# Two residual blocks on one core: the first expert steps reordered, the stacked tile filled by batch, both expert weights centred as two row tiles

### What does this kernel compute?

```python
x = x + _L0_conv_ref(_ln_c(x), Wqkv, bqkv, Wout, bout, 8)     # q k^T over tokens, softmax, times v
t = _to_tokens(x)                                             # (B, S, D), S = 1024, D = 64
t = t + _L0_ffn_ref(_ln_t(t), Wr, br, W1, b1, W2, b2, gamma, beta)

# in _L0_ffn_ref, E = 8 experts, F = 128, K = 2:
logits = jnp.mean(x, axis=1) @ Wr + br
routing_weights = jax.nn.softmax(logits, axis=-1)
expected_loads = routing_weights.sum(axis=0) * (N / B)
scale = jnp.where(expected_loads > capacity, capacity / expected_loads, 1.0)
routing_weights = jax.nn.softmax(routing_weights * scale, axis=-1)
top_w, top_i = jax.lax.top_k(rw_tok, K)                       # rw_tok: the same row for every token
top_w = jax.nn.softmax(top_w, axis=-1)
h = jax.nn.gelu(jnp.einsum('nd,edf->enf', xf, W1) + b1[:, None, :], approximate=False)
y = jnp.einsum('enf,efd->end', h, W2) + b2[:, None, :]
out = jnp.einsum('ne,end->nd', w_dense, y).reshape(B, S, D)
out = _layer_norm(out + x, gamma, beta)
```

### What does the change do?

W1 and W2 are loaded in four transfers so that each fills all 128 partitions; each is centred as two row tiles (upper and lower 64 partitions), W1 in one call and W2 where the second half of W1 was centred. ScalarE evacuates both earlier. The stacked tile of pair 0 is copied in two parts, one for each batch. VectorE makes UF of pair 2 before that of batch (1, 1), and UF of pair 3 after the biases; it gives the indices in three parts. TensorE drops six keep-awake matmuls, and does `down(1)` before `up(2)` and `spread2(3)`. Not shown in the diff: renamed semaphores (`s["uf"]` becomes one semaphore for each batch, `s_uf[i]`), the declarations, and the waits in `spread2` that follow from the new names.

```diff
@@ -189,7 +189,7 @@
         ps_aw = pB[:, 0:HALF]
         ps_b1, ps_mt, ps_cb = ps_p1, ps_vb, [q[:, 388:392] for q in small_bank]
         ps_w1 = [pM[:, :], pB[:, HALF:N]]
-        ps_w2 = pB[:, HALF:N]
+        ps_w2 = [pM[:, 0:HALF // 2], pB[:, HALF:HALF + HALF // 2]]
         ps_st, ps_sc = pM, [pS, pB]
 
         ps_rt3 = [q[0:3 * G2, 0:P // 2].bitcast(BF16) for q in (pS, pS, pS, pB)]
@@ -241,13 +242,20 @@
                     sp.dma_start(X[0:C, p, b * HALF:(b + 1) * HALF],
                                  x_cha[b * C:(b + 1) * C, p, 0:HALF]).then_inc(s_x[p], 16)
 
-            for p in range(NP):
+            for b in range(2):
+                cols = slice(b * HALF, (b + 1) * HALF)
+                for half, src, done in ((0, HI, s["hi"]), (1, LO, s["lo"])):
+                    sp.wait_ge(done, b + 1)
+                    for h in range(2):
+                        sp.dma_start(ST[half * C:(half + 1) * C, b, h * HALF:(h + 1) * HALF],
+                                     src[h * C:(h + 1) * C, 0, cols]).then_inc(s_st[b], 16)
+            for p in range(1, NP):
                 for half, src, done in ((0, HI, s["hi"]), (1, LO, s["lo"])):
                     sp.wait_ge(done, 2 * p + 2)
                     for h in range(2):
                         sp.dma_start(ST[half * C:(half + 1) * C, 2 * p:2 * p + 2, h * HALF:(h + 1) * HALF],
                                      src[h * C:(h + 1) * C, p, :].rearrange("c (b n) -> c b n", b=2)
-                                     ).then_inc(s_st[p], 16)
+                                     ).then_inc(s_st[p + 1], 16)
             for p in range(NP):
                 for b in range(2):
                     sp.wait_ge(s_fin[2 * p + b], 1)
@@ -263,7 +271,10 @@
             for p in range(2):
                 act.dma_start(XT[:, p, HALF:N], x_tok[:, p, HALF:N]).then_inc(s_xh[p][1], 16)
             act.dma_start(cst[:, :], consts).then_inc(s_cst, 16)
-            act.dma_start(w12_sb[:, :], w12).then_inc(s_w12, 16)
+            for part, done in ((0, s_w1), (1, s_w2)):
+                for h in range(2):
+                    act.dma_start(w12_sb[h * C:(h + 1) * C, part * HALF:(part + 1) * HALF],
+                                  w12[part * C:(part + 1) * C, h * HALF:(h + 1) * HALF]).then_inc(done, 16)
             act.dma_start(cstb[:, :], constb).then_inc(s_cstb, 16)
             for p in range(NP):
                 for b in range(2):
@@ -333,6 +344,7 @@
             split_w1(0)
             evac_gram(0)
             evac_u(0)
+            split_w1(1)
             evac_u(1)
             evac_u(2)
             softmax_exp(0)
@@ -341,13 +353,13 @@
             evac_b1(0)
             evac_mt(0)
             softmax_exp(1)
-            split_w1(1)
+            act.wait_ge(s["w2p"], 1)
+            for h in range(2):
+                nc.scalar.copy(w2c[:, h * HALF // 2:(h + 1) * HALF // 2], ps_w2[h]).then_inc(s["w2v"], 1)
             evac_b1(1)
             evac_mt(1)
             for p in range(NP):
                 evac_scores(p)
-            act.wait_ge(s["w2p"], 1)
-            nc.scalar.copy(w2c[:, :], ps_w2).then_inc(s["w2v"], 1)
             round_hi(0, 0)
             act.wait_ge(s["rx1"], 1)
             nc.scalar.activation(rout[:, 2, :], rout[:, 1, :], ACT.Exp).then_inc(s["rexp1"], 1)
@@ -461,7 +473,7 @@
                 nc.gpsimd.tensor_copy(w1g[:, p % 2, k, b, :, :], w1hl[:, bass.ds(expert, 1), :, :]).then_inc(s["w1g"], 1)
 
             def load_experts(p):
-                pool.wait_ge(s["top"], 2)
+                pool.wait_ge(s["top"], min(p + 1, 3))
                 experts = [[load_expert(p, k, b) for b in range(2)] for k in range(TOP)]
                 for k in range(TOP):
                     for b in range(2):
@@ -487,6 +499,7 @@
             pool.wait_ge(s["brzz"], 1)
             nc.gpsimd.tensor_copy(brz[:, :].rearrange("p (b k e) -> p b k e", b=4, e=E)[:, :, 0, :],
                                   w("br").unsqueeze(1).broadcast_to([P, 4, E])).then_inc(s["brz"], 1)
+            pool.wait_ge(s["a_sb"], 1)
             low_w1(0)
             low_w1(1)
             low(0, 0)
@@ -494,7 +507,7 @@
             pool.wait_ge(s["top"], 1)
             pool.wait_ge(s["w1h"], 2)
             pool.wait_ge(s["w1l"], 2)
-            pool.wait_ge(s["w2v"], 1)
+            pool.wait_ge(s["w2v"], 2)
             experts = [[0, 0], [0, 0]]
             for b in range(2):
                 experts[1][b] = load_expert(0, 1, b)
@@ -504,8 +517,9 @@
             low(1, 0)
             pool.wait_ge(s["wkd"], 1)
             gather_w2(0, experts)
+            experts = load_experts(1)
             low(1, 1)
-            gather_w2(1, load_experts(1))
+            gather_w2(1, experts)
             for p in range(2, NP):
                 low(p, 0)
                 low(p, 1)
@@ -771,18 +785,19 @@
             nc.vector.scalar_tensor_tensor(out=rsm[:, 6, :], in0=rx[:, 1, B * E:], scalar=1.0, in1=rsm[:, 2, :],
                                            op0=ALU.subtract, op1=ALU.mult).then_inc(s["rx3"], 1)
 
+            normal2(2, 0)
             dve.wait_ge(s["half_tanh"], 1)
             nc.vector.tensor_scalar(wk[:, :, 0], rsm[:, 7, :], -0.5, 0.5, ALU.mult, ALU.add)
             nc.vector.tensor_scalar(wk[:, :, 1], rsm[:, 7, :], 0.5, 0.5, ALU.mult, ALU.add).then_inc(s["wkd"], 1)
 
+            normal2(2, 1)
+            indices(2)
+            indices(3).then_inc(s["top"], 1)
             normal2(1, 1)
-            for i in range(2, B):
+            for i in range(4, B):
                 last = indices(i)
             last.then_inc(s["top"], 1)
-            for p in range(2, NP):
-                for b in range(2):
-                    normal2(p, b)
-            dve.wait_ge(s["top"], 2)
+            dve.wait_ge(s["top"], 3)
             dve.wait_ge(s["iota"], E)
             for k in range(TOP):
                 last = nc.vector.tensor_copy(i8f[:, k, :], i8[:, :, k])
@@ -806,6 +821,8 @@
             link(nc.vector.tensor_tensor(be(hb[:, 0, :]), be(hb[:, 2, :]),
                                          b2c[:, :].unsqueeze(1).broadcast_to([P, B, E]), ALU.mult))
             nc.vector.reduce_sum(c2[:, :], be(hb[:, 0, :]), AX_X).then_inc(s["c2d"], 1)
+            normal2(3, 0)
+            normal2(3, 1)
             dve.wait_ge(s["c2d"], 1)
 
             def evac_z(p):
@@ -955,8 +972,7 @@
                 pe.wait_ge(s["t"], 2 * p + 2)
                 if p == 0:
                     pe.wait_ge(s["wrd"], 2)
-                    pe.wait_ge(s["w1h"], 1)
-                    pe.wait_ge(s["w1f"], 1)
+                    pe.wait_ge(s["w2v"], 2)
                 else:
                     pe.wait_ge(s["sr"], p)
                 for q in range(4):
@@ -1035,17 +1051,22 @@
                     pe.wait_ge(s["vv"], 2 * p + h)
                 spread(rb3[p][h], h * CH // 2, CH // 2, p).then_inc(s["rb3"], 1)
 
-            def centre_w1(h):
-                pe.wait_ge(s_w12, 16)
-                mm(ps_w1[h], cf("cend", 0, C), w12_sb[0:C, h * HALF:(h + 1) * HALF], start=True,
-                   stop=True).then_inc(s["w1p"], 1)
+            def centre_w1():
+
+                pe.wait_ge(s_w1, 32)
+                pe.wait_ge(s["wcv"], 1)
+                for h in range(2):
+                    mm(ps_w1[h], half(cf("cend"), h), half(w12_sb[:, 0:HALF], h), start=True,
+                       stop=True).then_inc(s["w1p"], 1)
 
             def centre_w2():
+                pe.wait_ge(s_w2, 32)
                 pe.wait_ge(s["w1h"], 2)
                 pe.wait_ge(s["w1f"], 2)
-                for e in range(E):
-                    last = mm(ps_w2[:, e * C:(e + 1) * C], w12_sb[C:P, e * F:(e + 1) * F], cf("cend", C, P)[:, 0:C],
-                              start=True, stop=True)
+                for e in range(E // 2):
+                    for h in range(2):
+                        last = mm(ps_w2[h][:, e * C:(e + 1) * C], half(w12_sb[:, HALF + e * F:HALF + (e + 1) * F], h),
+                                  half(cf("cend"), h)[:, 0:C], start=True, stop=True)
                 last.then_inc(s["w2p"], 1)
 
             def warm_up(n):
@@ -1053,11 +1074,6 @@
                 pe.wait_ge(s["wz"], 1)
                 for _ in range(n):
                     mm(pM[:, :], wz[:, 0:P], wz[:, :], start=True, stop=True)
-
-            def keep_awake(n):
-
-                for _ in range(n):
-                    mm(pB[:, 0:HALF], wz[:, 0:P], wz[:, :], start=True, stop=True)
 
             warm_up(20)
             pe.wait_ge(s_cst, 16)
@@ -1070,10 +1086,9 @@
             last.then_inc(s["wcp"], 1)
             warm_up(5)
             gram(0)
-            centre_w1(0)
+            centre_w1()
             gram(1)
             transpose_u(0)
-            pe.wait_ge(s["wcv"], 1)
             att_p1(0)
             transpose_u(1)
             gram(2)
@@ -1087,7 +1102,7 @@
             att_s(1)
             conv(0, 0)
             conv(0, 1)
-            centre_w1(1)
+            centre_w2()
             conv(1, 0)
```

(42 more changed lines are left out.)

### What does the profiler show before the change?

The page is one execution under the profiler, slowest core; times in us unless marked ns, Lnnn a source line. Parts: engine busy times, 40 slices in busy tenths (PEclk is TensorE's granted clock), DMA queues, the critical chain, the costliest instruction groups (busy, mean ns, idle before and its releaser), DMA issues.

```text
span 111.8 us, 2260 instructions
## 1 busy us (share of the span) xinstructions
PE 92.6 (83%) x753; PEld 49.4 (44%) x755; DVE 70.8 (63%) x258; ACT 48.0 (43%) x82; POOL 32.3 (29%) x77
## 2 busy tenths in 40 slices
PE   5979998998999999979782998559999999988300
PEld 2325697897273367759430263122242333333100
DVE  0299999944789789699939008625175183669830
ACT  0008145275621021227358290996887778230000
POOL 5000040000040000044247491078270640573400
PEclk9999999999999999999999999999999999999975
DMA  3999993000000000001701606134000043036255
GB/s 62 322 416 402 324 344 98 6 0 0 0 6 0 0 0 6 0 0 25 166 9 24 166 1 161 25 88 100 6 0 0 0 110 84 0 82 150 50 129 153
DMA packets 6314, 9.82 MB, mean 88 GB/s; under 512 B 928, under 2 KB 3232, under 8 KB 6304
## 3 DMA queue, kind: packets, MB, share of 16 engines
q1 hardware_dynamic: 4784, 6.77, 22.4%
q10 hardware_dynamic: 1520, 2.92, 7.9%
HBM read 5.49 MB, written 2.10 MB: 68 GB/s over the span
## 4 chain that ended last, share of the span: by engine, by line
PE 58%; DVE 15%; DMA 8%; ACT 6%; issue 5%; SPq 2%; ACTq 1%; DVEq 1%
PE pC L1177 12%; DMA cst<-consts_dram 6%; PE pC L938 5%; PE pS L879 4%; PE pA L950 4%; PE pA L889 3%; PE pB L879 3%; DVE UF L663 3%; PE pB L1153 2%; ACT SQ L394 2%; PE pM L980 2%; DMA ST<-LO 2%; PE pC L1169 2%; PE pA L1153 2%; ACT U L279 2%
## 5 line engine op out<-in xcount | busy, mean ns | idle before, releaser
L445 POOL TENSOR_TENSOR LO<-UF,HI 128x512 f16<-128x512 f32 x8 | 9.2, 1160 | 23.9 <-ACT HI L313 23.0
L1177 PE MATMUL pC<-H,w2g 128*64 128x512 f32 x64 | 15.9, 602 | 0.0
L562 DVE BATCH_NORM_STATS2 bst<-XT 128x6 f32<-128x128 f32 x32 | 7.1, 282 | 4.9 <-DMA XT<-x_tok_dram 4.9
L381 ACT ACTIVATE H<-pA,b1s 128x1024 f32<-128x1024 f32 x6 | 6.7, 1115 | 5.3 <-DVE b1s L799 2.9
L1055 PE MATMUL pM<-wz 128*128 128x512 bf16 x25 | 7.6, 471 | 1.3 <-POOL wz L438 1.3
L451 POOL TENSOR_TENSOR w1hl<-SQ,w1hl 128x512 f16<-128x512 f32 x2 | 2.3, 1162 | 22.2 <-ACT SQ L302 22.2
L229 POOL TENSOR_TENSOR XT<-XT,T 128x512 f32<-128x512 f32 x6 | 7.5, 1269 | 4.0 <-DVE XT L841 4.0
L817 DVE TENSOR_SCALAR U<-pC,c,wsm 128x512 f32<-128x512 f32 x8 | 6.2, 801 | 2.5 <-ACT SQ L394 1.6
L630 DVE BATCH_NORM_STATS2 bst<-pA 128x6 f32<-128x128 f32 x32 | 6.9, 283 | 0.6 <-PE pA L950 0.5
L461 POOL COPY w1g<-w1hl 128x256 f16 x14 | 5.1, 402 | 7.3 <-issue 5.2
L394 ACT ACTIVATE SQ<-pC,c 128x512 f32<-128x512 f32 x8 | 5.4, 689 | 3.8 <-PE pC L1177 2.9
(11 more groups left out here) (218 smaller groups left out, 185.1 us busy)
## 6 DMA issues: line engine op xcount, KB each, us to landing
out_dram<-XT SPq DMA_DIRECT2D x14, 128.0 KB, 2.4
XT<-x_tok_dram SPq DMA_DIRECT2D x2, 512.0 KB, 8.6
X<-x_cha_dram SPq DMA_DIRECT2D x8, 128.0 KB, 9.9
X<-x_cha_dram ACTq DMA_DIRECT2D x8, 128.0 KB, 10.3
ST<-HI SPq DMA_DIRECT2D x8, 128.0 KB, 2.4
ST<-LO SPq DMA_DIRECT2D x8, 128.0 KB, 2.4
XT<-x_tok_dram SPq DMA_DIRECT2D x2, 256.0 KB, 4.6
XT<-x_tok_dram ACTq DMA_DIRECT2D x2, 256.0 KB, 4.8
```

The lines of the kernel that those rows point to most:

```text
L381: nc.scalar.activation(H[:, step % 2, b, :], h_ps[b][:, :], ACT.Gelu, bias=bias, scale=1.0 / (S_U * S_W)).then_inc(s["gelu"], 1)
L445: nc.gpsimd.tensor_tensor(LO[:, p, cols], UF[:, p, cols], HI[:, p, cols], ALU.subtract).then_inc(s["lo"], 1)
L562: return nc.vector.bn_stats(bst[:, p, j, :], XT[:, p, j * P:(j + 1) * P].rearrange("p (b c) -> p c b", b=2))
L1177: last = mm(half(y_ps[:, b * HALF:(b + 1) * HALF], h), w2g[:, p % 2, b, k, :], H[:, step % 2, b, h * HALF:(h + 1) * HALF], start=False, st ...
```

### How fast was the old version?

| | |
|---|---|
| median of 3 runs | 113.78 us (113.63, 113.78, 116.27) |
| profiled execution, its time | 113.6 us |
| profiled execution, its span | 111.8 us |
| mean granted TensorE clock | 0.981 |
| TensorE matmul busy | 92.6 us, 83% of the span |
| VectorE busy | 70.8 us, 63% |
| ScalarE busy | 48.0 us, 43% |
| GpSimd busy | 32.3 us, 29% |

### What was predicted before the run?

Between 43 and 74 us the order of the engines' queues was taken to bound the kernel. The terms together bring the moment rows 4.5 us earlier: 113.8 - 4.5 = 109.3 us; predicted 109.4 us, 8 in 10 between 108.3 and 111.3.

### What happened to the run time?

New time over old: 0.953, so faster.

| | kernel before | changed kernel |
|---|---|---|
| median | 115.33 us (10 runs) | 108.54 us (10 runs) |
| shortest to longest | 113.42 to 116.84 us | 108.45 to 108.65 us |
| profiled execution, time and span | 113.6 and 111.8 us | 108.56 and 106.8 us |
| granted clock of that execution | 0.981 | 0.981 |

The ratio is 0.953, with a 95% interval of 0.950 to 0.956; it leaves out the longest runs of the kernel before, so the medians lie further apart (0.941) than it does. Two things are seen at once: the shortest run is 5.0 us shorter (113.42 to 108.45), and the changed kernel has lost the spread of 3.4 us that the kernel before has.

The account below looks back on a forecast made before the run.

Parts of the forecast that it names:

- First term: Before spread2: W2's centring goes ahead of the scores; of its 1.9 us on TensorE, 0.6 us is gained.
- second term: First expert: stacked tile filled by batch moves the first GELU from 57.12 to about 55.4, 1.7 us earlier.
- third term: Residual matmuls: 2.06 us wait for UF of pair 2 goes; they start near 58 instead of 61.27.
- Fourth term: Third step's GELU, waiting 2.95 us for b1s, moves from 69.77 to 64.3; first moment rows from 74.14 to 69.6.
- The rival, a falling clock: First expert steps: without six keep-awake matmuls, some 8 us of matmuls take twice as long, 117 us; over 2% slower 0.03.

Follow-up runs that it names:

- front half: Kernel before with only the change's four weight transfers, row-tile centring of both weights, W2 centred early, bias matmuls ahead of the root; shortest 113.53 us, ratio 0.985.

### Why was the prediction right?

**The main cause: three waits on the order of VectorE's and the DMA queue's work.** The prediction put a gain of 4.5 us on the first expert steps and gave 109.4 us; the changed kernel takes 108.54 us, inside the range of 108.3 to 111.3 us. Its shortest run is 5.0 us below the shortest of the kernel before, and each part is shown by a run that takes it out of the changed kernel again, whose shortest run is 108.45 us:

| taken out of the changed kernel | shortest run | costs |
|---|---|---|
| VectorE's bias sums ahead of the last UF passes | 112.22 us | 3.8 us |
| VectorE's UF of pair 2 ahead of the residual matmuls | 110.64 us | 2.2 us |
| the stacked tile's copy by batch | 109.43 us | 1.0 us |

These are the shortest of four or five runs each, and the changed kernel was not run beside them. The traces agree: the first moment rows came 3.75 us later in the first, the residual matmuls 2.08 us in the second, and the first expert matmul 1.30 us in the third. The costs add up to 7.0 us and not to 5.0 us, because a wait that is put back swallows part of what the other parts gain: with the bias sums late, ScalarE waited 4.57 us before the third step's GELU. The largest is the smallest edit: two passes on UF move behind thirteen small instructions. VectorE in the kernel before, and in the changed kernel below it (b1s are the bias sums, spread2 is L1014 and L1030):

```profile
66.98 0.69 DVE L663 TENSOR_TENSOR UF<-T,pS 128x512 f32<-128x512 f32 x1 [5.77 <-PE pS L1014]
67.85 0.69 DVE L663 TENSOR_TENSOR UF<-T,pM 128x512 f32<-128x512 f32 x1 [0.18 <-PE pM L1014]
...
69.52 0.34 DVE L799 TENSOR_REDUCE b1s<-hb 128x8 f32<-128x64 f32 x2
```

```profile
60.59 0.34 DVE L814 TENSOR_REDUCE b1s<-hb 128x8 f32<-128x64 f32 x2
...
65.59 0.69 DVE L677 TENSOR_TENSOR UF<-T,pS 128x512 f32<-128x512 f32 x1 [3.06 <-PE pS L1030]
```

Before, b1s was ready at 69.8 us, since those passes waited for TensorE to spread the root for pair 3; nothing in b1s needs that. Put into the kernel before alone, this edit shortened the way from down(1) to the moment rows by 2.9 us in the trace, and the shortest run by 1.6 us (113.61 to 112.04); where the rest of the 2.9 us went is open.

**First term, W2's centring off the path: right direction, half the size.** The prediction held that 0.6 us of the 1.9 us of W2's centring would be gained, since TensorE could then spread the root as soon as VectorE had it, and took the root's own time as fixed. In the changed kernel spread2 does follow the root at once, but the root itself is 0.23 us later (45.77 against 45.54), which leaves 0.28 us. The trace shows where the 0.23 us comes from. The four weight transfers are issued by ScalarE's queue, 2.77 us instead of 0.45 us, so the queue reaches its first computation at 10.80 us instead of 8.85 us; the centring of W1 now waits for that and starts at 13.24 us instead of 12.74 us, and half of this half microsecond survives to the root. The front half put alone into the kernel before made the first UF 0.2 us earlier, and its shortest run was 113.53 us, against 113.42 us. The prediction had not looked at the start of the kernel.

**Second and third term: right to within 0.2 us.** The second term was the stacked tile filled by batch, so that the first expert no longer waits for the copy of both: first GELU predicted at 55.4, measured at 55.60. The prediction had the expert's index release the first matmul near 54. It started at 54.42, but VectorE had the index at 53.3 us: what held the matmul was TensorE's own spreading of the root for pair 2, up to 53.70, and the 0.72 us behind it in which it loads the index. The third term was UF of pair 2 made early: residual matmuls predicted near 58, measured at 58.16. Its price was foreseen too. The second step's first GELU gained only 0.27 us (59.89 to 59.62), its later one 3.0 us (63.64 to 60.63) where 2.7 us were predicted.

**Fourth term: right, 0.6 us too small.** This was the bias sums ahead of pair 3, and down(1) ahead of spread2(3). The third step's GELU was predicted at 64.3 and came at 63.97; the first moment rows were predicted at 69.6 and came at 69.03. The step that was mis-sized is the way from spread2(3) through the UF of pair 3, its rounding and the squares to the rows: the prediction allowed 3.1 us, and it took 2.6 us (66.42 to 69.03), since they follow one another closely (the last UF ends at 67.16 and the squares start at 67.72).

**The rival, a falling clock: the right mechanism, in the wrong kernel.** The prediction gave it as the way to 117 us that the change drops six keep-awake matmuls, and that TensorE's clock then falls in the waits and some 8 us of matmuls take twice as long. In the trace of the changed kernel the granted clock is 1.00 in every stretch of 2 us from 44 to 100 us, and its ten runs spread only from 108.45 to 108.65 us; those of the kernel before spread from 113.42 to 116.84 us. The prediction's argument against the rival, that the kernel before has waits of 2 us without harm, read one execution with a clock of 0.981 as the rule. With the waits of the kernel before filled with idle matmuls and its order untouched, twelve runs lay between 113.58 and 113.94 us, beside seventeen unfilled between 113.61 and 116.98 us. The changed kernel has no wait of TensorE longer than 1.2 us in the expert steps, where the kernel before has one of 2.06 us. All three kernels that took one part out of it again have a wait of 2.0 to 3.2 us there, and their profiled runs all show the half clock right behind it. One such fall cost 1.5 us in the run with UF of pair 2 late, not 8 us.

So of the 6.8 us between the medians (115.33 and 108.54) 5.0 us are order, and the other 1.8 us are spread, of which the filling of the waits took back 1.4 us: the clock. A late pair of DMA issues may make up part of the rest; it was seen in one trace. The prediction started from a median of three runs, 113.78 us, two of which were among the short ones, and had no term for the spread. That its number came within 0.9 us of the measured one is in part luck: the same 4.5 us taken from the median of ten runs, 115.33 us, would have given 110.8 us.

The Trainium skill, "TensorE: Matmul & The Clock Gate", Part 1, gives the clock two states, cold at 1.2 GHz and busy at 2.4 GHz, and says that the hardware looks at TensorE's activity on a beat of its own, which does not start with the kernel. The runs here agree: the granted clock in the fallen stretches is 0.50, which is the 1.2 GHz of the two levels of 1.2 and 2.4 GHz, and waits of the same length have it behind them or not. In the kernel before with the front half of the change, one execution has a wait of 2.02 us with the clock at 1.00 behind it and one of 2.06 us with the clock at half; the kernel before has the same 2.06 us without a fall.

### What carries over to other kernels?

When an engine's queue is strictly in order, look for small results that many wait for (here a bias of 128x8 numbers) behind large passes that wait for something else, and let them change places. Run the kernel often enough to see its spread: a kernel whose runs vary by 2 or 3% may be losing TensorE's clock behind its waits (of about 2 us here), and closing those waits then pays twice. One profile at full clock does not rule this out. A transfer that is cut into more issues costs the issuing engine time at the head of its queue, so ask what that engine has to do next.

### What did the runs show of the hardware?

- The granted clock fell to half behind single waits of TensorE: with the copy for both batches awaited, it was 0.50 from 56 to 59 us behind a wait of 2.00 us; with UF of pair 2 late it was 0.50 from 61 to 63 us behind one of 2.49 us; with the bias sums late it was 0.50 from 69 to 75 us behind one of 3.22 us. Behind a wait of 2.02 us and one of 2.06 us in other traces it stayed at 1.00. In stretches of 1 us the kernel with UF of pair 2 late shows (busy us, granted clock, DMA share, GB/s):

```profile
59.00:60.00 1.00, 0.00 (x0) 1.00 0.00 0
60.00:61.00 1.00, 0.76 (x4) 0.54 0.73 176
61.00:62.00 1.00, 1.00 (x6) 0.50 0.40 94
...
64.00:65.00 1.00, 1.00 (x8) 1.00 0.00 0
```

- In that trace the fall comes at the end of the wait (it ended at 60.24), so that the matmuls that were waited for pay for it. It cost 1.54 us there; for the front half alone and for the bias sums early, put into the kernel before, it cost 1.59 and 1.64 us (7.96 and 8.01 us from the residual matmuls to down(1), against 6.37 us). With the waits filled by matmuls on constant data no run of twelve was over 113.94 us.
- One pair of issues of 128 KB transfers took 2.50 us instead of 1.27 us, and put the first expert matmul off by 1.3 us (57.22 against 55.94). In the changed kernel batch 0's copies are issued by 50.98 us and its first matmul starts only at 54.42, so such a delay of them would have room. Batch 1's are issued by 53.55 us and its matmuls start at 55.49 us; the last of these issues starts near 52.95 us, and with the median of 2.0 us from issue to landing of these copies, by estimate about half a microsecond of room is left there.
- The sixteen matmuls that centre W2 took 2.00 us one after another on the same 64 rows; as two row tiles side by side they run from 28.88 to 29.98, 1.1 us.
